# Another order of stages in each engine's step of a recurrent-attention and expert kernel on eight cores

**Trace summary.** The page is one execution under the profiler, slowest core; times in us unless marked ns, Lnnn a source line. Parts: engine busy times, 40 slices in busy tenths (PEclk is TensorE's granted clock), DMA queues, the critical chain, the costliest instruction groups (busy, mean ns, idle before and its releaser), DMA issues.

```text
span 441.5 us, 11960 instructions; the slowest of 8 cores (433.9 to 441.5 us)
## 1 busy us (share of the span) xinstructions
PE 376.4 (85%) x4170; PEld 321.3 (73%) x4170; DVE 354.7 (80%) x932; ACT 332.9 (75%) x855; POOL 310.0 (70%) x340
## 2 busy tenths in 40 slices
PE   0133879799899999999999999999998999987774
PEld 0123667678798989888888888888886878875652
DVE  5618488879899999899989898989798989977433
ACT  1426556757989898988898989898986998976441
POOL 5284489664888888797988898889885856334211
PEclk9997798979999999999999999999998999999875
DMA  8939967856639493949295939484947000000000
GB/s 175 232 123 255 214 177 176 202 146 167 158 98 185 140 226 111 184 121 239 81 206 145 213 99 209 130 188 115 209 137 164 9 19 2 2 1 1 2 0 25
DMA packets 16986, 58.36 MB, mean 132 GB/s; under 512 B 1912, under 2 KB 6560, under 8 KB 12832
## 3 DMA queue, kind: packets, MB, share of 16 engines
q1 hardware_dynamic: 10144, 40.82, 31.2%
q0 software_dynamic: 6784, 16.78, 23.8%
HBM read 74.07 MB, written 0.29 MB: 168 GB/s over the span
## 4 chain that ended last, share of the span: by engine, by line
PE 54%; issue 15%; DVE 12%; DMA 4%; ACT 4%; POOL 2%; SPq 0%; ACTq 0%; DVEq 0%; POOLq 0%
PE b_shared L1480 9%; PE b_shared L1518 7%; PE b_shared L1504 6%; PE b_X L1682 4%; DMA x_other<-in_x 4%; PE b_shared L1492 4%; PE b_shared L1770 3%; DVE conv L1071 2%; PE b_shared L1734 2%; PE b_P L1670 2%; DVE neg_P L1150 2%; PE b_shared L1655 2%; PE b_s L1750 2%; PE b_shared L1646 1%; PE b_s L1716 1%
## 5 line engine op out<-in xcount | busy, mean ns | idle before, releaser
L1071 DVE SCALAR_TENSOR_TENSOR conv<-b_shared,conv_w,conv 128x255 f32<-128x255 f32 (+2 forms) x192 | 82.8, 472 | 19.6 <-ACT conv L829 19.2
L67 POOL TENSOR_TENSOR expert_lo<-weights_raw,expert_hi 128x512 f16<-128x512 f32 x64 | 73.8, 1157 | 6.5 <-DMA expert_hi<-in_wexp 6.2
L880 ACT CAST X_XT<-b_X 128x256 f16<-128x256 f32 x160 | 60.2, 384 | 8.3 <-PE b_X L1682 8.1
L67 POOL TENSOR_TENSOR front_w_lo<-weights_raw,front_w_hi 128x512 f16<-128x512 f32 x48 | 58.4, 1235 | 10.1 <-DMA out_w_hi<-in_wattn 9.8
L1150 DVE TENSOR_TENSOR neg_P<-b_P,level_masks 128x128 f16<-128x128 f32 x160 | 45.2, 282 | 15.9 <-PE b_P L1670 15.3
L1670 PE MATMUL b_P<-X_XT,A_hi 128*128 128x64 f16 x384 | 43.8, 196 | 5.0 <-ACT X_XT L880 2.7
L1682 PE MATMUL b_X<-neg_P,X_XT 128*128 128x64 f16 x320 | 39.3, 195 | 2.0 <-DVE neg_P L1150 1.7
L745 POOL TENSOR_TENSOR E_strict_beta<-E_incl_beta,identity_beta 128x512 f32<-128x512 f32 x16 | 20.3, 1269 | 29.1 <-DVE E_incl_beta L1105 29.1
L1682 PE MATMUL b_X<-X_XT,neg_P 128*128 128x64 f16 x320 | 39.0, 194 | 0.0
L1670 PEld LDWEIGHTS b_P<-X_XT,A_hi 128*128 128x128 f16 x384 | 30.2, 102 | 11.3 <-issue 4.3
L1480 PE MATMUL b_shared<-xT_hi,front_w_hi 128*128 128x256 f16 x128 | 26.8, 294 | 11.1 <-PEq L77 7.9
(11 more groups left out here) (281 smaller groups left out, 1410.0 us busy)
## 6 DMA issues: line engine op xcount, KB each, us to landing
weights_raw<-in_wattn SPq DMA_DIRECT2D x16, 1024.0 KB, 7.3
weights_raw<-in_wexp SPq DMA_DIRECT2D x16, 1024.0 KB, 9.6
expert_hi<-in_wexp POOLq DMA_DIRECT2D x16, 512.0 KB, 10.5
front_w_hi<-in_wattn POOLq DMA_DIRECT2D x16, 384.0 KB, 9.9
decay_rows<-decay_scratch SPq DMA_DIRECT2D x16, 256.0 KB, 7.4
out_w_hi<-in_wattn POOLq DMA_DIRECT2D x8, 256.0 KB, 13.4
x_other<-in_x SPq DMA_DIRECT2D x7, 256.0 KB, 12.3
small_inputs<-in_small SPq DMA_DIRECT2D x1, 265.0 KB, 3.1
```

Of the source, the lines that this page charges most:

```text
L67: return g.tensor_tensor(S[lo][:, slot, here], S["raw"][:, raw % RAWS, cols], S[hi][:, slot, here], ALU.subtract)
L880: a.copy(grown(XX[x.q], ch, k), grown(b_X, ch, k)).then_inc(s_X[ch], 1)
L1071: ins = v.scalar_tensor_tensor(cv[:, m, old:], src, tap_weight(S, x.j, m, tap), cv[:, m, old:], ALU.mult, ALU.add)
```

**Old kernel.**

| | before |
|---|---|
| median of 3 runs (lowest to highest) | 443.89 us (443.08 to 444.22) |
| the profiled execution: time, span of its slowest core | 443.65 us, 441.5 us |
| spans of the 8 cores | 433.9 to 441.5 us |
| PE / DVE / ACT / POOL busy | 85% / 80% / 75% / 70% |
| chain that ended last: PE, issue, DVE, DMA, ACT | 54%, 15%, 12%, 4%, 4% |

**Reference program.**

```python
xn = layernorm(x)                                   # x: 8 x 256 x 256
# branch s: gated delta rule with 16 key heads, 32 value heads of 128
qkv = silu(conv4(xn @ W_qkv)); q, k = l2norm(q), l2norm(k)
beta, decay = sigmoid(xn @ W_b), exp(-exp(A_log) * softplus(xn @ W_a + dt_bias))
# for each token: state = state * decay; delta = (v - k.state) * beta
#                 state = state + k (x) delta;  o = q.state
y = o * silu(xn @ W_z); s = (y * rsqrt(mean(y*y) + 1e-6) * norm_w) @ W_out
# branch g: 8 experts, the top 2 of a router, each gelu(xn @ w1 + b1) @ w2 + b2
#           (whether an expert is active at all is asked over the tokens of all 8 sequences)
out = x + s * silu(ffn(xn))
```

**Modification.** Every engine's list is ordered anew, with lags to match. TensorE's list mostly is the old cycle begun at another place: the old tail of the list is now its head, with all its lags one higher. Within the cycle some stages trade places (`to_channels`, `other_T`, `solve(1)`, `correct(1)`, `state`, `project_qk`, `project_z`, `level_P` against `level_X`). On VectorE `norms` and `norms_floor` now come before `other_stats`, which waits for a load. `LAG` is 13 instead of 8, the tables follow the new order. No stage's own instructions are changed. Of the lists, TensorE's is shown whole in its changed first half and VectorE's in the part about `other_stats`.

```diff
-LAG = 8
+LAG = 13
...
-            "qk_tok": [(4, "prod"), (0, "own_l"), (1, "other_T")],
+            "qk_tok": [(4, "prod"), (1, "other_T"), (0, "own_l")],
...
-            "y_T": [(-3, "other_T"), (7, "counts"), (-3, "qk_tok"), (1, "prod")],
+            "y_T": [(-3, "other_T"), (-3, "qk_tok"), (7, "counts"), (1, "prod")],
...
         P_bank_before = [
             {1: [(1, 6, 1)],
-             2: [(0, 1, 0)],
+             2: [(1, 6, 1)],
...
             {1: [(0, 2, 0)],
              2: [(0, 3, 0)],
-             3: [(0, 2, 1)],
+             3: [(0, 3, 0)],
...
# VectorE
+                at_lag(5, residual, 0)
+                at_lag(4, mask, 0, 1)
+                at_lag(3, norms)
+                at_lag(7, other_probs)
+                at_lag(0, own_probs)
+                at_lag(4, mask, 1, 0)
+                at_lag(3, norms_floor)
+                at_lag(3, other_stats)
+                at_lag(2, conv, 0, 2)
...
-                at_lag(3, residual, 0)
-                at_lag(2, mask, 1, 0)
-                at_lag(1, other_stats)
-                at_lag(1, norms)
-                at_lag(10, other_counts)
-                at_lag(8, other_probs)
-                at_lag(9, other_choice)
-                at_lag(1, norms_floor)
-                at_lag(0, conv, 0, 2)
-                at_lag(4, y_norm)
...
# TensorE
             def step(at_lag):
+                at_lag(3, level_X, 0, 0)
+                at_lag(2, qk_to_tokens)
+                at_lag(4, residual, 0)
+                at_lag(1, project_qk)
+                at_lag(4, level_X, 6, 1)
+                at_lag(3, level_P, 1, 0)
+                at_lag(5, tail_out)
+                at_lag(4, correct, 0)
+                at_lag(2, project_z)
+                at_lag(1, own_logits)
+                at_lag(12, count)
+                at_lag(3, level_X, 1, 0)
+                at_lag(4, tail_bias)
+                at_lag(3, level_X, 0, 1)
+                at_lag(4, state)
+                at_lag(3, level_P, 2, 0)
+                at_lag(2, hidden, 0)
+                at_lag(3, level_X, 2, 0)
+                at_lag(3, level_P, 1, 1)
+                at_lag(1, project_v)
+                at_lag(2, to_channels)
+                at_lag(3, level_P, 3, 0)
+                at_lag(0, own_router)
+                at_lag(3, level_X, 1, 1)
                 at_lag(4, on_state)
                 at_lag(3, level_P, 2, 1)
-                at_lag(2, to_channels)
                 at_lag(3, level_X, 3, 0)
+                at_lag(2, other_T)
                 at_lag(3, level_X, 2, 1)
-                at_lag(4, tail_gates)
                 at_lag(2, product, 0)
                 at_lag(3, level_P, 3, 1)
...
                 at_lag(3, solve, 0)
-                at_lag(2, level_X, 0, 0)
+                at_lag(1, bias_only)
                 at_lag(3, level_P, 6, 1)
-                at_lag(1, bias_only)
-                at_lag(1, qk_to_tokens)
-                at_lag(3, residual, 0)
-                at_lag(2, level_P, 1, 0)
-                at_lag(0, project_qk)
-                at_lag(3, level_X, 6, 1)
-                at_lag(3, correct, 0)
-                at_lag(2, level_X, 1, 0)
-                at_lag(1, project_z)
-                at_lag(2, level_X, 0, 1)
-                at_lag(2, level_P, 2, 0)
-                at_lag(3, state)
-                at_lag(1, hidden, 0)
-                at_lag(2, level_P, 1, 1)
-                at_lag(11, count)
-                at_lag(0, own_router)
-                at_lag(2, level_X, 2, 0)
-                at_lag(0, project_v)
-                at_lag(4, tail_out)
-                at_lag(2, level_X, 1, 1)
-                at_lag(1, other_T)
-                at_lag(2, level_P, 3, 0)
```

More of the change, by code:

```diff
@@ L798, in step @@
             def step(at_lag):
-                at_lag(3, weigh_k)
-                at_lag(3, A_lo)
                 at_lag(2, other_rstd)
[L802 to L805, removed]
+                at_lag(1, head_lo, 0)
                 at_lag(2, expert_lo, 2)
-                at_lag(1, head_lo, 0)
-                at_lag(2, expert_lo, 3)
-                at_lag(1, head_hi)
                 at_lag(1, head_lo, 1)
                 at_lag(1, head_lo, 2)
+                at_lag(1, head_hi)
+                at_lag(5, rms)
+                at_lag(5, y_unit)
+                at_lag(2, expert_lo, 3)
+                at_lag(0, expert_hi)
                 at_lag(2, decays_strict)
+                at_lag(1, head_lo, 3)
+                at_lag(1, expert_lo, 0)
+                at_lag(4, gated_1)
                 at_lag(1, entering)
[L814 to L817, removed]
+                at_lag(1, expert_lo, 1)
+                at_lag(2, A_lo)
+                at_lag(2, weigh_k)
+                at_lag(1, unit)
             drive(step)
@@ L1010, in step @@
             def step(at_lag):
[L1011 to L1023, removed]
@@ L1024, in step @@
-                at_lag(0, b1_gelu)
[L1025 to L1032, removed]
-                at_lag(1, own_gelu)
[L1034 to L1056, removed]
+                at_lag(6, grow, 0, 0)
+                at_lag(5, squares)
+                at_lag(8, y_square)
+                at_lag(4, newest, 0)
+                at_lag(7, grow, 6, 1)
+                at_lag(7, D_full, 0)
+                at_lag(6, grow, 1, 0)
+                at_lag(5, silu_z)
+                at_lag(6, grow, 0, 1)
@@ new lines, in step @@
+                at_lag(7, S_hi)
+                at_lag(5, gelu, 0)
+                at_lag(6, grow, 2, 0)
+                at_lag(5, gelu_hi, 0)
+                at_lag(6, grow, 1, 1)
+                at_lag(5, qk_hi)
+                at_lag(8, tail_silu)
+                at_lag(4, newest, 1)
+                at_lag(4, own_exp)
+                at_lag(6, grow, 2, 1)
+                at_lag(7, q_state)
+                at_lag(0, b1_gelu)
+                at_lag(7, right_side, 1)
+                at_lag(7, tail_bias)
@@ new lines, in step @@
+                at_lag(6, grow, 3, 0)
+                at_lag(5, other_hi)
+                at_lag(6, grow, 3, 1)
+                at_lag(1, own_gelu)
+                at_lag(5, v_tok)
+                at_lag(7, D_hi, 1)
+                at_lag(6, right_side, 0)
+                at_lag(6, grow, 4, 0)
+                at_lag(12, other_exp)
+                at_lag(8, y_hi)
+                at_lag(5, other_gelu)
+                at_lag(4, gelu, 1)
+                at_lag(6, grow, 4, 1)
+                at_lag(7, tail_gates)
@@ L1058, in _ @@
+                at_lag(4, gelu_hi, 1)
+                at_lag(6, grow, 5, 0)
+                at_lag(7, D_full, 1)
+                at_lag(4, silu, 0)
+                at_lag(6, grow, 6, 0)
+                at_lag(6, grow, 5, 1)
+                at_lag(5, A_hi)
+                at_lag(6, D_hi, 0)
+                at_lag(4, silu, 1)
             act.wait_ge(S["s_c2"], 32)
@@ L1396, in step @@
             def step(at_lag):
[L1397 to L1426, removed]
-                at_lag(1, b1_lo)
[L1428 to L1441, removed]
-                at_lag(3, residual, 0)
-                at_lag(2, mask, 1, 0)
-                at_lag(1, other_stats)
-                at_lag(1, norms)
-                at_lag(10, other_counts)
-                at_lag(8, other_probs)
-                at_lag(9, other_choice)
-                at_lag(1, norms_floor)
@@ L1450, in step @@
-                at_lag(0, conv, 0, 2)
-                at_lag(4, y_norm)
+                at_lag(5, residual, 0)
[7 more added lines that the diff above has]
+                at_lag(2, conv, 0, 2)
+                at_lag(13, actives)
+                at_lag(12, other_counts)
@@ new lines, in step @@
+                at_lag(2, conv, 0, 1)
+                at_lag(4, mask, 2, 0)
+                at_lag(3, unit)
+                at_lag(6, y_norm)
+                at_lag(2, conv, 0, 0)
+                at_lag(5, S_lo)
+                at_lag(4, mask, 1, 1)
+                at_lag(3, other_norm)
+                at_lag(4, mask, 3, 0)
+                at_lag(3, gelu_lo, 0)
+                at_lag(4, mask, 2, 1)
+                at_lag(5, right_side_1)
+                at_lag(3, qk_T)
+                at_lag(2, conv, 1, 2)
@@ new lines, in step @@
+                at_lag(3, tail_join)
+                at_lag(4, mask, 3, 1)
+                at_lag(2, conv, 1, 1)
+                at_lag(3, other_lo)
+                at_lag(4, mask, 4, 0)
+                at_lag(6, tail_add)
+                at_lag(2, conv, 1, 0)
+                at_lag(3, decays)
+                at_lag(2, own_choice)
+                at_lag(4, mask, 4, 1)
+                at_lag(3, expert_add)
+                at_lag(4, mask, 5, 0)
+                at_lag(5, residual, 1)
+                at_lag(5, gated_0)
@@ new lines, in step @@
+                at_lag(1, b1_lo)
+                at_lag(10, other_choice)
+                at_lag(2, own_gates)
+                at_lag(3, other_logits)
+                at_lag(4, mask, 5, 1)
```

(51 more changed lines are left out.)

**Estimate beforehand.** The prediction took TensorE to bound the kernel from about 115 to 320 us; gains of 1 (middle), 0.75 (chain near 50 us) and 0.5 us (tail), about 2.3 us, took 443.9 to 441.6 us, range 434 to 448 us.

**Effect.** New time over old: 1.0100, so slower.

| | before | after |
|---|---|---|
| median of 6 runs (lowest to highest) | 443.46 us (442.97 to 444.22) | 447.57 us (446.0 to 450.86) |
| ratio, 95% interval | | 1.0100 [1.0062, 1.0138] |
| profiled execution: time, span of the slowest core | 443.65, 441.5 us | 446.96, 444.9 us |
| spans of the 8 cores; their mean | 433.9 to 441.5; 437.9 us | 435.4 to 444.9; 439.6 us |

The change made the kernel slower by 4.1 us, 1.0%.

The account below looks back on a forecast made before the run.

Parts of the forecast that it names:

- In the middle an order can win back only TensorE's idle 0.24 us in each 25 us: From about 115 to 320 us, TensorE-bound: about 2 us idle over 205 us, half of it counted, 1 us gained.
- `norms` and `norms_floor` leave the chain behind the load, 0.75 us: Near 50 us on VectorE: norms (0.58 us) and norms_floor (0.17 us) move into idle time before the load wait, gaining 0.75 us.
- The tail gains 0.5 us: In the tail, TensorE waits on one job's serial chain, whose stages keep their dependencies; 0.5 us gain given.
- The strongest way to the other side: Middle: TensorE meets a 0.45 us wait from closer neighbours, 5.4 us in 12 full jobs, giving 448 us; slower chance 0.26.

**Why the prediction was wrong.**

The prediction was 441.6 us, faster; measured were 447.57 us, slower by 1.0%: inside the stated range of 434 to 448 us, but on the other side of the time before.

**The main cause.** The new order laid two VectorE stages whose operands are all in SBUF (the memory on the chip) against GpSimd's large operations, the low halves of the weights (`expert_lo` and `head_lo`, 1.16 us each), and it left the loads of the other sequences too little time. First, `y_norm` went from 0.16 to 1.01 us and the two halves of `other_norm` together from 0.73 to 1.46 us in each step that carries another sequence. The period there, from the start of `similarities` in one job to its start in the next, went from 22.4 to 23.56 us, 4.1 us between jobs 2 and 6 on a core that waits for no load. With the two stages, and the GpSimd stage `unit`, back in their old places they took 0.16 and 0.74 us and the period was 22.8 us, so about 3 of the 4 us are theirs. The rest is open: there TensorE still waited up to 0.78 us in a step for a mask that VectorE's new list has in a later place. Second, on five of the eight cores VectorE waited for the loads 1.6 to 6.6 us in all; before, most of that wait was for the first load, and at most 1.9 us for later ones. With the stages put back alone the ratio to before was 1.0137 [1.0094, 1.0181] (448.9 us), with the loads issued first alone 0.9983 [0.9955, 1.0011] (444.44 us), with both 0.9857 [0.9837, 0.9878] (438.67 us). So the late loads hide what the stages give, and the new order without the two faults is faster than before. What the load put first would do for the kernel before was not tried, so how much of the 1.4% is the order's is open.

**"In the middle an order can win back only TensorE's idle 0.24 us in each 25 us": the step that failed.** It was worth a gain of 1 us in the sum; measured was a loss of about 4 us between jobs 2 and 6, in the mean of the eight cores. The full TensorE was read as a floor on both sides: it was busy 24.76 of 25.00 us, so the others were taken to have slack. The bound holds for a gain (the later steps mostly went from 21.34 to 21.22 us, 0.5 us over jobs 6 to 12) and says nothing on a loss. VectorE was busy 23.3 to 24.1 us of each 25 between 120 and 195 us and had little room; with 0.85 and 0.73 us more in each step it held TensorE up, whose busy time between 170 and 195 us fell from 24.80 to 23.83 us. Durations, too, were taken to stay as they were when the order changed, and two of them did not.

**"`norms` and `norms_floor` leave the chain behind the load, 0.75 us": seen on some cores, undone by later loads on others.** Before, every core waited 4.4 to 7.0 us for the first load; after, with `norms` done ahead of it, 0 to 1.8 us. On core 3 job 0 reached `similarities` 0.7 us earlier (62.2 against 62.9 us), but in the mean of the eight cores 0.5 us later. Between jobs 0 and 2 the cores with no later wait for a load (1, 3 and 7) gained 2.4 to 4.1 us, more than the 0.75 us can explain; on core 3 TensorE was granted a clock of 1.00 between 70 and 95 us against 0.86 before, and how the gain divides is open. On core 2 the second load was issued at 59.44 us, where before it had left at 55.6 to 58.5 us, by core, took 14.10 us instead of 8.0 to 10.2, and cost 4.8 us. The load queue issues the next weights and then `x_other` only behind GpSimd's last `expert_lo`, and GpSimd's list, which I did not follow, now has two more parts of `head_lo`, and `head_hi`, ahead of that. Four cores issued this load no later than 57.4 us all the same, so that list is at most part of the reason; that the load is late is shown, why it took longer is not.

**"The tail gains 0.5 us"** had the right sign and was too small: from job 12 to the end the eight cores took 108.8 us in the mean instead of 110.5, a gain of 1.7 us (core 3 alone 0.4 us). The prediction gave no mechanism for it, and no run isolates one.

**The strongest way to the other side** named waits of `level_P(2, 0)` and `level_X(2, 1)` behind nearer neighbours, 448 us. The figure is close by luck and the reason is not the one found. Waits of this kind are there in the later steps, at `level_X(2, 1)` among others, 0.27 us at a time, 1.6 us in six of them between 210 and 320 us, but the period fell all the same.

**Why the two stages grew.** `y_norm` began at 187.05 us, 0.17 us after a low half of GpSimd had begun, and ended 0.02 us after that did, while operations that read PSUM, such as `conv` with 0.85 us for a pair, kept their length beside the same low halves. The page "SBUF — State Buffer" of the Trainium skill, section "SBUF: two separate sides", has VectorE and GpSimd arbitrate for one pair of SBUF ports by an exclusive lock: a VectorE operation in a two-port mode or with two SBUF inputs and a GpSimd operation do not share it; the one that starts first has it for the whole instruction, and the other blocks. For the large operations the trace agrees, by the numbers just given. For small ones the measurement differs and decides: in the kernel before, `y_norm` took 0.16 us in the midst of a 128x4 power operation of GpSimd that lasted 1.01 us. That is why the old places cost nothing.

**What to carry to other kernels.**

When lists of in-order engines are reordered, write beside each SBUF-only stage of VectorE what GpSimd runs at that moment, and look at the engine that is second busiest: that the first engine is full bounds the gain, not the loss. Issue small loads that gate a stage ahead of large ones on the same queue, and judge by all cores, since the slowest one shows a load that came late on it alone. Undo suspects together as well as one at a time: here the two stages put back or the loads issued first, either alone, left the kernel no faster than before, and both made it 1.4% faster.

**What the runs showed of the hardware.**

- A VectorE operation of 128x4 elements takes 0.16 us, or 1.01 us beside a 128x512 operation of GpSimd, and 0.16 us beside GpSimd's power operations on 128x4.
- A 256 KB load behind 1 MB weight loads took 7.1 to 20.1 us from issue to landing when issued in the first 100 us of the changed kernel, and differed between cores of one execution: medians of 7.7 us on one core and 15.4 us on another.
- TensorE's new list with the old lists of the other engines took 474.76 us, with their new ones 447.57 us, for the same instructions.
- Between 70 and 95 us TensorE was granted a clock of 1.00 after the change on a core that met no late load, and of 0.81 on the core whose VectorE waited 4.8 us for one; in that core's trace the lower level shows from 75 us on, behind a stretch (65 to 75 us) in which TensorE was busy for 5.87 of 10.00 us.
